# A shared expert's down product over 128 partitions instead of 64

## The chip, the cores and the metric

The kernel runs on one core of a Trainium2 chip. The metric is device time in microseconds (us) of one execution; where several are given, their median. A lower number is better.

## The reference, cut to what matters

The program computes a two-layer vision tower over 64 images of 197 tokens with 128 features: patch embedding, an attention, a mixture of experts, a gated Toeplitz mixer, and a second mixture of experts with a shared expert. The change lies in the last of these, which for every token computes (cut to its core):

```
shared_out = silu(x_flat @ shared_gate) * (x_flat @ shared_up) @ shared_down   # (n,64) @ (64,128)
probs = softmax(x_flat @ router)              # 8 experts, the 2 best are kept
y = (silu(x @ W_gate[e]) * (x @ W_up[e])) @ W_down[e]    # (n,64) @ (64,128) for each e
out = shared_out + sum_e combine[:, e] * y[e]
```

All experts have a hidden width of 64. Eight routed experts are therefore 512 hidden rows, which the kernel holds as four groups of 128 partitions (two experts in each); the shared expert is a fifth group of only 64 rows.

## The kernel before, in words

The last stage, `finish` (line 1797), takes the tokens in 33 units of six tokens times 64 images, that is 384 columns (`COL`), or three blocks of 128 rows (`NT = 3`). Each engine runs its own program, written out by hand in `step`, and they meet at semaphores. The steps are software pipelined. Step n does three things at once: `front` is unit n (output projection of the mixer, residual, layer norm, transposes "normT", router), `backs` is unit n-1 (the experts), and `lead` is unit n+1 (its inputs turned, "xsT", and its u product and mixed values turned). Steps -1, 0, 1 and the last two are written out; the ones between run in a loop whose body holds three steps. The experts of unit n-1 are thus computed in steps 1 to 33, so each of their lines runs 33 times.

TensorE (PE) works through a step in this order (lines 1999 to 2065): gate and up products of two groups (`gate_up`, L1986), the projection (L2008), gate and up of the third group, the turned routing weights `combT` (L2015), the shared expert's gate and up as one 128-row product "sh" (L1986), gate and up of the fourth group, the broadcast of the routing weights over the hidden rows "bc0" to "bc3" (L2022), the turned inputs of unit n+1 (L2028), then the down products that this case is about (L2034 and L1996), between them the transposes of the normed rows (L2041) and the router (L2049), and at the end the u product (L2058) and the mixed values (L2064).

The down products of a unit all accumulate in one PSUM bank "down", in three column ranges of 128. The hidden activations are the stationary operand, the down weights the moving one. The shared expert opens the sum (`start=j == 0`), then `down(0)` to `down(3)` add the four groups. Each float32 product is recorded as two weight loads (PEld) and two matmuls (PE), so L2034 has six of each in a step and every `down(i)` has six.

What the others do around this: ScalarE (ACT) applies silu to the gates (L2074, L2091); for the shared expert it writes partitions 64 to 127 of `gs`. VectorE (DVE) multiplies by the up product; for the shared expert (`shared`, L2139) it writes only partitions 64 to 127 of `gu[:, NC1, :]`, for PSUM's rows 64 to 127 hold its up product. VectorE then multiplies the four groups by their broadcast routing weights (L2204, "bc"), in the order 0 to 3, and `down(i)` waits for the i-th of these. Before that VectorE has computed the routing weights from GpSimd's (POOL's) exponential of the router's output (L1974), which takes more than 4 us. In `down(...)` and around it:

```
wait(pe, read, n - 1, "sh")             # L2032: before the shared product
wait(pe, read, n - 1, f"bc{i}")         # L1994: before down(i)
nc.tensor.matmul(psum("down")[:, j * D:(j + 1) * D], gu[:, i, j * D:(j + 1) * D], w["down"][:, i, :], ...)   # L1996
```

The weights `sdown` are an SBUF tensor of 128 partitions; a DMA in an earlier stage (line 1601) fills partitions 64 to 127. At the start of `finish`, POOL clears some constants (L1940 to L1946), waits for its five memsets through `cst`, copies the mixed values of unit 0 (`copy`, L1950) and adds a bias to its residual (L1954). VectorE also waits for `cst` once, before its first step.

Of the kernel before, what the change touches and what calls it, by code (L numbers as in the profile page):

```python
# [21 lines left out]
D = 128  # L22
# [32 lines left out]
def hold(eng, sem, value, passed):  # L55

    eng.wait_ge(sem, value)
    eng.sem_inc(passed, 1)
# [1521 lines left out]
E1, F1 = 8, 64  # L1580
NC1 = E1 * F1 // D
# [215 lines left out]
def finish(nc, t, keep, w, mixer, front):  # L1797
# [13 lines left out]
    with ExitStack() as ctx:  # L1811
# [12 lines left out]
        gu = l.sb("f_hidden", [D, NC1 + 1, COL])  # L1824
# [23 lines left out]
        staged, resb, cst, held = (l.sem(n) for n in ("f_staged", "f_res_bias", "f_const", "f_pool_held"))  # L1848
# [9 lines left out]
        def psum(s):  # L1858
            return bank[order.index(s) % nb]

        def take(pe, n, s):

            i = order.index(s) - nb
            while True:
                back = i // NS
                name, k = parts(order[i % NS])
                if name != "spare":
                    unit = n + back + ahead[name]
                    if not isinstance(n, int) or 0 <= unit < NU1:
                        pe.wait_ge(read[name], count[name] * unit + k + 1)  # L1870
                        return
                    if n + back < -1:
                        return
                i -= nb

        def wait(eng, sems, unit, s):

            name, k = parts(s)
            eng.wait_ge(sems[name], count[name] * unit + k + 1)

        def each_step(eng, step):

            step(-1, 2, -1, True, False, False)
            step(0, 0, 0, True, True, False)
            step(1, 1, 0, True, True, True)
            with eng.Fori(0, (NU1 - 3) // 3) as it:
                for r in range(3):
                    step(3 * it + r + 2, (r + 2) % 3, it + (r + 2) // 3, True, True, True)
            step(NU1 - 1, (NU1 - 1) % 3, (NU1 - 1) // 3, False, True, True)
            step(NU1, NU1 % 3, NU1 // 3, False, False, True)  # L1890
# [3 lines left out]
        with nc.Block() as block:  # L1894
# [43 lines left out]
            @block.gpsimd  # L1938
            def _(pool):
                nc.gpsimd.memset(cons[:, 0, :], EPS).then_inc(cst, 1)  # L1940
                nc.gpsimd.memset(cons[:, 1, :], -0.5).then_inc(cst, 1)
                nc.gpsimd.memset(cons[:, 2, :], 2.718281828459045).then_inc(cst, 1)
                nc.gpsimd.memset(split[:, :, :].bitcast(F32), 0.0).then_inc(cst, 1)
                for i in range(3):
                    pool.sem_inc(stored[i], 32)
                nc.gpsimd.memset(cons[:, 3, :], 0.0).then_inc(cst, 1)  # L1946
                pool.wait_ge(cst, 5)

                def copy(n):
                    nc.gpsimd.tensor_copy(stage[:, :, :], mixer[:, :, bass.ds(n * TU, TU)].rearrange("p c t -> p t c")).then_inc(staged, 1)  # L1950

                def bias(par, half):
                    pool.wait_ge(rin[par], 32 * half + 32)
                    nc.gpsimd.tensor_tensor(res[:, par, :, :], res[:, par, :, :], w["bo"][:, :].unsqueeze(1).broadcast_to([D, NT, D]), ALU.add).then_inc(resb, 1)  # L1954

                copy(0)
                bias(0, 0)

                def step(n, par, half, lead, front, backs):
                    if not front:  # L1960
                        return
                    pool.wait_ge(mvr, n + 1)
                    nc.gpsimd.tensor_tensor(vare[:, :], mv[:, :, 1], cons[:, 0, 0:NT], ALU.add).then_inc(veps, 1)
                    nc.gpsimd.tensor_tensor(nmean[:, :], cons[:, 3, 0:NT], mv[:, :, 0], ALU.subtract).then_inc(veps, 1)
                    pool.wait_ge(veps, 2 * n + 2)
                    nc.gpsimd.tensor_tensor(rstd[:, :], vare[:, :], cons[:, 1, 0:NT], ALU.pow).then_inc(rsr, 1)
                    pool.wait_ge(rsr, 2 * n + 1)
                    nc.gpsimd.tensor_tensor(shift[:, :], nmean[:, :], rstd[:, :], ALU.mult).then_inc(rsr, 1)
                    if lead:
                        hold(pool, filled["mixT"], 2 * n + 2, held)  # L1970
                        copy(n + 1)
                        bias((par + 1) % 3, half + (par + 1) // 3)
                    pool.wait_ge(lsr, n + 1)
                    nc.gpsimd.tensor_tensor(lexp[:, :, :].rearrange("p j e -> p (j e)"), cons[:, 2, :], lsub[:, :, :].rearrange("p j e -> p (j e)"), ALU.pow).then_inc(expr_, 1)  # L1974

                each_step(pool, step)

            @block.tensor
            def _(pe):
                def step(n, par, half, lead, front, backs):  # L1980
# [12 lines left out]
                    def down(i):  # L1993
                        wait(pe, read, n - 1, f"bc{i}")  # L1994
                        for j in range(NT):
                            x = nc.tensor.matmul(psum("down")[:, j * D:(j + 1) * D], gu[:, i, j * D:(j + 1) * D], w["down"][:, i, :], start=False, stop=i == NC1 - 1, skip_group_check=True)  # L1996
                        return x
# [32 lines left out]
                    if backs:  # L2030
                        take(pe, n, "down")
                        wait(pe, read, n - 1, "sh")  # L2032
                        for j in range(NT):
                            nc.tensor.matmul(psum("down")[:, j * D:(j + 1) * D], gu[F1:D, NC1, j * D:(j + 1) * D], w["sdown"][F1:D, :], start=j == 0, stop=False, skip_group_check=True)  # L2034
                        down(0)
                        down(1)
                    if front:
# [15 lines left out]
                    if lead:  # L2053
# [7 lines left out]
                        for h in range(2):  # L2061
# [3 lines left out]
                            x.then_inc(filled["mixT"], 1)  # L2065

                each_step(pe, step)

            @block.scalar
# [41 lines left out]

            @block.vector
            def _(v):
                v.wait_ge(cst, 5)

                def step(n, par, half, lead, front, backs):
                    u = n - 1
# [169 lines left out]
```

## Time and profile before

| | |
|---|---|
| Median of three runs | 1464.04 us (1462.13 to 1464.86) |
| Profiled execution | 1463.87 us, of which the profiled span is 1462.0 us |
| PE busy | 1335.1 us (91% of the span) |
| VectorE, ScalarE, GpSimd busy | 1036.2, 868.6, 564.5 us |
| First instruction of the last stage | 970.9 us from the span's start |
| L2034: matmuls, median of one | 198, 272 ns |
| L1996: matmuls, median of one | 792, 275 ns |

A matmul's recorded duration includes the time through the pipeline, so consecutive ones overlap: what a matmul costs is the distance from its start to the next one's start, not its duration. In the timeline, consecutive instructions of one line stand as one row with a count; its length runs from the first start to the last end. The distance between two matmuls in it is therefore (length minus the duration of one) divided by (count minus one). "idle before <-releaser" is shown only where the engine sat idle.

### The profile page before, as it was taken

The numbers are of one execution on the slowest core, as the hardware profiler recorded it, in microseconds if no ns is written. First come the engines' busy times: TensorE is split into PE (matmuls) and PEld (weight loads), VectorE is DVE, ScalarE is ACT, GpSimd is POOL, SyncE is SP. The second block draws the span as 40 slices with busy tenths as digits, with TensorE's granted clock in tenths as the row PEclk, the third lists the DMA queues.
The fourth block names the chain that finished last, engine by engine and source line by source line (L and its number), as shares of the span: only waits on it lengthen the run. The fifth ranks groups of instructions, "written<-read, shape, count | busy, mean of one in ns | idle before, by whom it ended". The sixth has DMA issues, their size and how long they took to land. (4 is left out here: it accounts for less than half of the span.)

```text
span 1462.0 us, 29356 instructions
## 1 busy us (share of the span) xinstructions
PE 1335.1 (91%) x8974; PEld 1154.7 (79%) x8974; DVE 1036.2 (71%) x3968; ACT 868.6 (59%) x2015; POOL 564.5 (39%) x684
## 2 busy tenths in 40 slices
PE   0989999999979998999997799969999999999998
PEld 0978999999766676666665577759999999999997
DVE  0566788889868888777775673227777777777776
ACT  1656877787655776877777794114444444444443
POOL 1122322233332554544645000015555555555553
PEclk9999999999779999999998899999999999999999
DMA  4422363313125044232322545740111111111110
GB/s 163 171 102 96 106 189 125 139 46 103 46 61 166 24 123 120 88 85 79 102 67 71 141 122 162 241 150 20 48 39 42 48 32 48 36 45 40 40 38 16
DMA packets 171413, 130.91 MB, mean 90 GB/s; under 512 B 10325, under 2 KB 166276, under 8 KB 168628
## 3 DMA queue, kind: packets, MB, share of 16 engines
q1 hardware_dynamic: 171316, 129.70, 29.7%
q8 instruction: 50, 0.82, 0.2%
q14 instruction: 47, 0.39, 0.1%
HBM read 96.87 MB, written 32.81 MB: 89 GB/s over the span
## 5 line engine op out<-in xcount | busy, mean ns | idle before, releaser
L1986 PE MATMUL ps_f<-f_xnT_parts,l_wide 128*128 128x384 f32 x891 | 180.9, 347 | 1.6 <-DVE f_h L2218 1.6
L1974 POOL TENSOR_TENSOR f_lexp<-f_consts,f_lsub 128x24 f32<-128x24 f32 x33 | 137.9, 4178 | 86.9 <-DVE f_lsub L2164 86.9
L1986 PEld LDWEIGHTS ps_f<-f_xnT_parts,l_wide 128*128 128x128 f32 x891 | 152.3, 190 | 4.8 <-issue 1.8
L1239 POOL TENSOR_TENSOR expert_rows_parts<-expert_rows,expert_rows_parts 98x512 fp32r<-98x512 f32 x64 | 82.8, 1294 | 157.6 <-ACT expert_rows_parts L1423 156.3
L2074 ACT ACTIVATE f_gate<-ps_f 128x384 f32<-128x384 f32 x132 | 65.0, 492 | 109.4 <-PE ps_f L1986 108.3
L591 PE MATMUL ps_tokens<-pixelsT,patch_wT 112*128 112x224 f32 (+1 forms) x560 | 118.3, 358 | 1.3 <-ACT pixelsT L749 1.1
L1996 PE MATMUL ps_f<-l_down,f_hidden 128*128 128x128 f32 x792 | 110.2, 283 | 0.0
L591 PEld LDWEIGHTS ps_tokens<-pixelsT,patch_wT 112*128 112x128 f32 (+1 forms) x560 | 102.2, 191 | 3.2 <-ACT pixelsT L749 1.3
L1283 PE MATMUL ps_e_ring<-expert_hidden,e_w 128*128 128x392 f32 x256 | 95.9, 498 | 6.2 <-ACT expert_hidden L1400 6.2
L1996 PEld LDWEIGHTS ps_f<-l_down,f_hidden 128*128 128x128 f32 x792 | 96.0, 192 | 4.1 <-DVE f_hidden L2204 0.2
L1276 PE MATMUL ps_e_hidden<-expert_in,e_w 128*128 128x392 f32 x256 | 96.7, 506 | 1.0 <-DVE expert_in L1500 1.0
L1300 PE MATMUL ps_e_ring<-expert_rows_parts,onehot 98*99 98x256 f32 x512 | 77.9, 298 | 19.9 <-issue 12.4
L1400 ACT ACTIVATE expert_hidden<-ps_e_hidden,e_bias_cols 128x392 f32<-128x392 f32 x128 | 67.9, 584 | 47.0 <-PE ps_e_hidden L1276 47.0
L1300 PEld LDWEIGHTS ps_e_ring<-expert_rows_parts,onehot 98*99 98x99 f32 x512 | 68.1, 175 | 26.0 <-issue 16.0
L1283 PEld LDWEIGHTS ps_e_ring<-expert_hidden,e_w 128*128 128x128 f32 x256 | 46.9, 189 | 47.7 <-issue 20.0
L1707 PE MATMUL ps_v<-toeplitz,mixer_values 99*64 99x198 f32 (+1 forms) x1024 | 76.1, 295 | 6.7 <-ACT mixer_values L1779 1.9
L514 POOL TENSOR_TENSOR ln_var_eps<-ln_meanvar,ln_eps 99x4 f32<-99x4 f32 x64 | 13.1, 205 | 174.3 <-DVE ln_meanvar L910 174.3
L1418 ACT ACTIVATE expert_rows<-ps_e_ring,slot_gate 98x128 f32<-98x128 f32 x256 | 72.9, 366 | 11.7 <-PE ps_e_ring L1291 10.1
L2135 DVE TENSOR_TENSOR f_hidden<-ps_f,f_gate 128x384 f32<-128x384 f32 x132 | 72.7, 550 | 8.5 <-PE ps_f L1986 3.0
L1276 PEld LDWEIGHTS ps_e_hidden<-expert_in,e_w 128*128 128x128 f32 x256 | 49.9, 198 | 36.4 <-issue 4.4
L578 PE MATMUL ps_pixelsT<-ident,pixels_cut 112*112 112x112 f32 (+1 forms) x560 | 67.2, 270 | 12.1 <-POOL attn_weights L502 7.6
L1707 PEld LDWEIGHTS ps_v<-toeplitz,mixer_values 99*64 99x64 f32 x1024 | 59.9, 136 | 23.1 <-DMA toeplitz<-scratch_apad 14.5
(235 smaller groups left out, 3444.3 us busy)
## 6 DMA issues: line engine op xcount, KB each, us to landing
pixels<-in_x SPq DMA_DIRECT2D x24, 1200.5 KB
toeplitz<-scratch_apad SPq DMA_DIRECT2D x128, 153.1 KB
wanted_tokens<-scratch_slots SPq DMA_DIRECT2D x16, 606.4 KB
scratch_h<-front_rows SPq DMA_DIRECT2D x8, 792.0 KB
scratch_xn<-xn SPq DMA_DIRECT2D x8, 792.0 KB
xn_rows<-scratch_xn SPq DMA_DIRECT2D x8, 792.0 KB
h_rows<-scratch_h SPq DMA_DIRECT2D x8, 792.0 KB
front_rows<-scratch_xs SPq DMA_DIRECT2D x16, 396.0 KB
```

What stands on the lines that cost most here:

```text
L591: x = nc.tensor.matmul(pO[:, 0:2 * ROWS], wT[0:n * PX, c, :], xT[0:n * PX, u % 2, c, :], start=c == 0, stop=c == len(CH) - 1)
L1239: nc.gpsimd.tensor_tensor(vp[:, b % 2, :, 1, :], vr_[:, b % 2, :, :], vp[:, b % 2, :, 0, :].bitcast(F32), ALU.subtract).then_inc(vlr, 1)
L1276: x = nc.tensor.matmul(hid[2 * (e % 2) + c][:, 0:GI * KTOP], w1[:, e, c * D:(c + 1) * D], ex[:, e, :, :].rearrange("p b k -> p (b k)"), st ...
L1283: x = nc.tensor.matmul(slot(f"out{e}")[:, 0:GI * KTOP], w2[:, e, c, :], hm[:, e % 2, c, :], start=c == 0, stop=c == 1)
L1300: x = nc.tensor.matmul(slot(f"spread{b}")[0:TP, q * 2 * D:(q + 1) * 2 * D], hot[:, b, j, q * TP:(q + 1) * TP], vp[:, b % 2, j, :, :].rearr ...
L1400: x = nc.scalar.activation(hm[:, e % 2, c, :], hid[2 * (e % 2) + c][:, 0:GI * KTOP], ACT.Gelu, bias=bcol[:, c, e:e + 1])
L1418: x = nc.scalar.activation(vr_[:, b % 2, j, :], slot(f"rows{b}")[0:SLOT2, j * D:(j + 1) * D], ACT.Copy, scale=slot_gate[:, bass.ds(c, 1)])
L1707: x = nc.tensor.matmul(o, mixer[0:TP, u * CPU + k, (2 * q + h) * B:(2 * q + h + 1) * B], toep[:, r, h, k, 0:SP - q * TP], start=q == 0, st ...
L1974: nc.gpsimd.tensor_tensor(lexp[:, :, :].rearrange("p j e -> p (j e)"), cons[:, 2, :], lsub[:, :, :].rearrange("p j e -> p (j e)"), ALU.pow ...
L1986: x = nc.tensor.matmul(psum(s)[:, 0:COL], w["wide"][:, a, c], xnp[:, b, :], start=p == 0, stop=p == 2)
L1996: x = nc.tensor.matmul(psum("down")[:, j * D:(j + 1) * D], gu[:, i, j * D:(j + 1) * D], w["down"][:, i, :], start=False, stop=i == NC1 - 1 ...
L2135: nc.vector.tensor_tensor(gu[:, i, :], psum(f"up{i}")[:, 0:COL], gs[:, i, :], ALU.mult).then_inc(read["up"], 1)
```

## The change

Two memsets are added at the start of the stage, both on POOL. They clear the partitions 0 to 63 that nothing wrote before: of the shared expert's hidden activations (384 columns) and of its down weights (128 columns). The two waits on `cst` go from 5 to 7. The shared expert's down product then takes all 128 partitions of both operands; the lower half adds zeros. It remains at its place, directly ahead of the first expert group's product. The number of matmuls and of their columns is as before.

```diff
@@ pool, start of finish
                 nc.gpsimd.memset(cons[:, 3, :], 0.0).then_inc(cst, 1)
-                pool.wait_ge(cst, 5)
+                nc.gpsimd.memset(gu[0:F1, NC1, :], 0.0).then_inc(cst, 1)
+                nc.gpsimd.memset(w["sdown"][0:F1, :], 0.0).then_inc(cst, 1)
+                pool.wait_ge(cst, 7)
@@ tensor, the shared expert's down product
                         for j in range(NT):
-                            nc.tensor.matmul(psum("down")[:, j * D:(j + 1) * D], gu[F1:D, NC1, j * D:(j + 1) * D], w["sdown"][F1:D, :], start=j == 0, stop=False, skip_group_check=True)
+                            nc.tensor.matmul(psum("down")[:, j * D:(j + 1) * D], gu[:, NC1, j * D:(j + 1) * D], w["sdown"][:, :], start=j == 0, stop=False, skip_group_check=True)
@@ vector
-                v.wait_ge(cst, 5)
+                v.wait_ge(cst, 7)
```

## Rows read from the trace of the kernel before

**Rows 1.** The profile's first line.

```profile
span 1462.0 us, 29356 instructions
```

**Rows 2.** Two stretches, PE alone: stretch, length, busy (matmuls), granted clock, DMA share, GB/s.

```profile
1447.30:1450.80 3.50, 3.50 (x13) 0.51 0.30 56
1000.00:1436.00 436.00, 436.00 (x3076) 1.00 0.17 40
```

**Rows 3.** All instructions of a line: ns min/median/max, first and last start, forms.

```profile
L2034 PE MATMUL ps_f<-l_sdown,f_hidden x198: 272/272/373, 1000.6 to 1455.0; 64*128 64x128 f32 x198
  issue: 5.7, 33
...
L1996 PE MATMUL ps_f<-l_down,f_hidden x792: 275/275/377, 1001.5 to 1457.9; 128*128 128x128 f32 x198
...
L2204 DVE TENSOR_TENSOR f_hidden<-f_hidden,ps_f x132: 544/547/555, 1000.4 to 1455.9; 128x384 f32<-128x384 f32 x132
```

**Rows 4.** Timeline of the ninth run, TensorE: start, length, instruction.

```profile
1113.71 0.49 PE L2028 MATMUL ps_f<-ident,front_rows 128*128 128x128 f32 x3
1114.13 0.74 PEld L2034 LDWEIGHTS ps_f<-l_sdown,f_hidden 64*128 64x128 f32 x6 [0.17 <-issue]
1114.13 0.93 PE L2034 MATMUL ps_f<-l_sdown,f_hidden 64*128 64x128 f32 x6
1114.99 1.41 PEld L1996 LDWEIGHTS ps_f<-l_down,f_hidden 128*128 128x128 f32 x12
1114.99 1.60 PE L1996 MATMUL ps_f<-l_down,f_hidden 128*128 128x128 f32 x12
...
1116.44 0.49 PE L2041 MATMUL ps_f<-ident,f_xn 128*128 128x128 f32 x3
...
1116.76 0.83 PE L1996 MATMUL ps_f<-l_down,f_hidden 128*128 128x128 f32 x6
```

**Rows 5.** Timeline of the ninth and tenth run, the other engines.

```profile
1114.07 1.95 DVE L2204 TENSOR_TENSOR f_hidden<-f_hidden,ps_f 128x384 f32<-128x384 f32 x4
1114.09 1.27 ACT L2098 ACTIVATE f_xn<-f_h,f_shift,f_rstd 128x128 f32<-128x128 f32 x3 [0.90 <-POOL f_shift L1968]
...
1119.17 4.18 POOL L1974 TENSOR_TENSOR f_lexp<-f_consts,f_lsub 128x24 f32<-128x24 f32 x1 [2.61 <-DVE f_lsub L2164]
...
1128.28 1.95 DVE L2204 TENSOR_TENSOR f_hidden<-f_hidden,ps_f 128x384 f32<-128x384 f32 x4
```

**Rows 6.** Timeline of the eleventh run; stretches that end within it cut the counts.

```profile
1133.39 4.18 POOL L1974 TENSOR_TENSOR f_lexp<-f_consts,f_lsub 128x24 f32<-128x24 f32 x1 [2.63 <-DVE f_lsub L2164]
...
1142.60 1.48 DVE L2204 TENSOR_TENSOR f_hidden<-f_hidden,ps_f 128x384 f32<-128x384 f32 x3
1143.36 0.82 PE L1996 MATMUL ps_f<-l_down,f_hidden 128*128 128x128 f32 x5
```

**Rows 7.** Timeline of the second run.

```profile
1015.06 1.95 DVE L2204 TENSOR_TENSOR f_hidden<-f_hidden,ps_f 128x384 f32<-128x384 f32 x4
1015.67 0.97 PEld L1996 LDWEIGHTS ps_f<-l_down,f_hidden 128*128 128x128 f32 x8 [0.19 <-DVE f_hidden L2204]
```

**Rows 8.** Timeline of the start of the last stage.

```profile
971.08 0.42 POOL L1943 MEMSET f_split<- 128x384 f32 x1
...
971.62 1.47 POOL L1950 COPY f_mixed<-mixer_values 128x768 f32<-128x768 f32 x1
...
978.54 0.41 PE L2064 MATMUL ps_f<-ident,f_mixed 128*128 128x128 f32 x1
```

**Rows 9.** Timeline of the last step.

```profile
1446.22 0.55 DVE L2218 TENSOR_TENSOR f_h<-ps_f,f_h 128x384 f32<-128x384 f32 x1
...
1446.92 0.94 PE L1986 MATMUL ps_f<-f_xnT_parts,l_wide 128*128 128x384 f32 x3 [1.63 <-DVE f_h L2218]
...
1454.46 1.95 DVE L2204 TENSOR_TENSOR f_hidden<-f_hidden,ps_f 128x384 f32<-128x384 f32 x4
...
1455.25 2.94 PE L1996 MATMUL ps_f<-l_down,f_hidden 128*128 128x128 f32 x24
```

## The prediction

> **What bounds the kernel now.** I read the page first, for where the span goes: of 1462.0 us [rows 1] the last stage has what lies behind some 971 [rows 8], about a third. Then the busy time by stretches, to see which engine bounds that stage: over 436 us in its middle TensorE is busy for every one of them, at a granted clock of 1.00 [rows 2]. In this stretch time that TensorE does not spend is time gained, as long as nobody whom TensorE waits for was about to be late. Third, the timeline of one step, since "busy" includes matmuls that merely overlap: what matters is the distance from one start to the next. Last, the same step on VectorE and GpSimd, to see how close behind TensorE they are.
>
> The distances inside a run of equal matmuls: for the third group, 128 partitions, six in 0.83 us of which the last lasts 0.275, so (0.83 - 0.275) / 5 = 0.111 us each [rows 3, 4]. The three 128-partition transposes of L2041 take 1116.76 - 1116.44 = 0.32 us to the next group's start, 0.107 to 0.11 each. Against this the surroundings of the shared product are slow in two places [rows 4]:
>
> - Going in: the three transposes of L2028 take 1114.13 - 1113.71 = 0.42 us to the first shared matmul, 0.10 more than the three of L2041. The weight load, which elsewhere runs under the matmul before it, here comes with 0.17 us of idle time before it, put down to issue; there are 33 such times, 5.7 us in all [rows 3].
> - Right after: the six shared matmuls spread over 0.93 - 0.272 = 0.66 us from first to last start, where five distances of 0.111 are 0.555: 0.10 more. The first lasts up to 373 ns, not 272 [rows 3], as if its load stood in the open.
> - Going out: from the first shared start to the first of group 0 it is 1114.99 - 1114.13 = 0.86 us, six distances of 0.111 and the 0.10 just counted make 0.77, so 0.09 to 0.10 more.
> - Right after that: twelve matmuls of group 0 and 1 have 1.60 - 0.275 = 1.325 us between first and last start against 11 x 0.111 = 1.22: again 0.10. The first lasts up to 377 ns.
>
> The same in one line: from the last start of L2028 (1113.71 + 0.49 - 0.27 = 1113.93) to the last of the twelve (1114.99 + 1.60 - 0.275 = 1116.315) are 2.385 us for 18 distances that would be 2.00. The excess is 0.385 us, half at each edge of the 64-partition group. Within the group, and within every 128-partition group, there is none.
>
> **The change part by part.** The forms say that only L2034 works on 64 partitions [rows 3]; its neighbours have 128. I take the excess as the price of going from one to the other: before the array may be loaded for the new height, the matmuls in flight leave it. With equal heights both edges vanish and the six matmuls run at the 0.111 us of L1996, whose shape they then have. Number, columns and type stay, so nothing is added on TensorE. Bounds: nothing gained (the excess belongs to something else at that place), and 0.385 x 33 = 12.7 us.
>
> The Trainium skill agrees on the kind of cost: TensorEngine Tiling (Array Packing), Key Properties, says that a change of tiling mode, unlike a change of tile, drains the engine. It gives no price; the rows do.
>
> What is late next? Group 0's loads need the first product of VectorE's L2204, since it is their stationary operand. In the ninth run this is written at 1114.07 + 0.547 = 1114.62 and group 0 starts at 1114.99, a margin of 0.37 us [rows 3 to 5]. The edge in and the one after it (0.195) and the edge out (0.09) come before that start, 0.284 together; 0.101 comes after it. So group 0 would start 0.284 earlier with a margin of 0.083. How much does it need? In the second run TensorE did wait for this very product, and its load began 1015.67 - (1015.06 + 0.547) = 0.06 us after it [rows 7]. That is enough here. But every third run is tighter: in the eleventh, 1143.36 - (1142.60 + 0.547) = 0.21 [rows 6]. There group 0 can start only 0.15 earlier, and the gain is 0.15 + 0.10 = 0.25. VectorE does not get earlier by itself within a step: from GpSimd's exponential to that product it is 1128.28 + 0.547 - 1119.17 = 9.66 us [rows 5], in the eleventh run 9.76 [rows 6], with little idle time inside, and the exponential follows the router, which follows group 0: 1119.17 - 1114.99 = 4.18 us. So the loop that would bound next has 9.66 + 0.06 + 4.18 - 0.10 = 13.80 us; TensorE's own step, 1133.39 - 1119.17 = 14.22 less 0.385, has 13.835. They nearly meet.
>
> The normed rows for the transposes are done at 1114.09 + 1.27 = 1115.36, and L2041 starts at 1116.44 [rows 4, 5]: 1.08 us of margin, no limit. Group 1 follows group 0 by six matmuls (0.67 us) while VectorE's products follow each other by (1.95 - 0.547) / 3 = 0.47, so it is never tighter than group 0.
>
> The sum, with the runs counted in the whole trace: of the 29 runs from the third to the 31st, 20 are like the ninth (margins 0.36 to 0.39) and nine like the eleventh (0.20 to 0.21). 20 x 0.385 = 7.70; 9 x 0.25 = 2.25. The first run has margin enough, 0.385. The second gains only what lies behind the start of group 0, 0.10. The last has 1455.25 - 1455.01 = 0.24 of margin: 0.18 + 0.10 = 0.28 [rows 9]. The 32nd lies between the second and the last, and I take the middle, 0.19. Together 10.9 us. Another hand-over from VectorE to TensorE, ahead of the last step, took 1446.92 - (1446.22 + 0.55) = 0.15 us [rows 9]. If group 0 needs that much behind its operand and not 0.06, the runs give 20 x 0.32 + 9 x 0.16 + 0.385 + 0.10 + 0.10 + 0.19 = 8.6.
>
> The two memsets: 64x384 and 64x128 on GpSimd. The trace has one of 128x384 at 0.42 us [rows 8]; the two together cost between nothing (they run beside each other as the small ones do) and 2 x 0.42. I take 0.5. Behind them on GpSimd waits the copy of the mixed values, which ended at 971.62 + 1.47 = 973.09 and is wanted by TensorE at 978.54 [rows 8]: 5.4 us of cover, also for 0.84. VectorE waits for the same two, and its first work of the stage is on TensorE's first transposes, which wait for a DMA. Cost nothing; without that cover 0.5 us, once. No DMA and no queue is touched.
>
> Own time of the profiled execution: 1463.87 (span 1462.0 and 1.87 around it). Less 10.9 it is 1453.0; the median of the runs is 0.17 higher, so 1453.2 us.
>
> **The rivals.**
>
> *A. The cost is a wait, not the height.* The shared product stands behind a semaphore wait (L2032), group 0 behind another (L1994). If the 0.19 us at each edge were what a wait costs, the change gains nothing: 1464.0. For it: the idle time is put down to issue [rows 3]. Against it: L2041 also stands behind a wait and has no excess at all; nor has group 2 behind its own [rows 4]. A half truth, that only the edge out or only the edge in goes, gives 33 x 0.19 = 6.4 less, 1457.6.
>
> *B. The hidden loads come into the open, slower.* If a load for 128 rows could not run under a matmul on the same rows, while one for 64 rows can, every one of the six would take the 0.21 us of the exposed first one in place of 0.11: 6 x 0.10 - 0.385 = +0.22 us per step, x 33 = +7.1, 1471.1. It decides from the fourth exposed load on. Against it stand the twelve loads of group 0 and 1, 1.41 us long beside 1.60 us of matmuls on the same 128 rows [rows 4]. The Trainium skill states such a rule: TensorE: Matmul & The Clock Gate, Part 3, says that weight loads overlap matmuls in flight only when their row groups differ. This trace disagrees, 0.111 us per load and matmul.
>
> *C. The clock.* In the last step TensorE ran 3.50 us at a granted 0.51, the 1.2 GHz level, after an idle gap [rows 2]. Shifted by 11 us this gap may or may not lower the clock: at most half of 3.50 comes or goes, 1.75 us. It widens the range and does not change the sign.
>
> *D. VectorE's loop takes more of the gain*, as with the 0.15 us above: 8.6 less, 1455.4.
>
> **How the numbers follow.** The height is the cause and both edges go: 0.85, of which 0.60 near 1453.2 and 0.25 near 1455.4 (D). Half goes: 0.06. Nothing goes (A): 0.06. Slower (B or its like): 0.03. The range runs from the full 12.7 with a clock stretch gone (1464.0 - 12.7 - 1.2 = 1450.1) to the half gain, 1457.6, rounded to 1458.0; it leaves out A, B and a little of the rest. About 0.2%, 2.9 us, is what a measurement of this kernel can tell from no change. Faster by more: 0.91. Within: 0.06. Slower: 0.03.
>
> **What would show it.** In the changed trace L2034 has the form 128*128 with 128x128; its first matmul lasts about 275 ns, no "issue" idle time stands ahead of its loads; L2028 to L2034 and the first to the last of L2034 take 0.33 and 0.56 us; L1996's twelve take 1.50 in length where no wait for VectorE precedes them. The busy stretch's step shrinks from 14.2 to about 13.85 us, and new idle time of TensorE's loads, released by L2204, shows up in every third step. If the excess stays with equal heights, A was right; if the loads of L2034 stand 0.2 us apart, B; if the step stays near 13.9 with waits in all steps, D.

## The result, and the profile after

The changed kernel takes 1454.66 us in the median (1451.82 to 1458.52), beside 1465.67 us (1462.13 to 1468.34) for the kernel before in the same series; the ratio is 0.9932, 95% interval 0.9916 to 0.9947. That is 10.0 us less by the ratio (7.8 to 12.3). The forecast was 1453.2 us and 10.9 less; the kernel before stood at 1464.04 us when it was made, 1.6 lower than in this series. A second series of both gave 0.9931 (0.9913 to 0.9950).

The profiled execution took 1452.03 us, 11.84 less than the one of before. Not all of this is the change: the last stage begins at 968.28 us, not 970.92, after stages that are the same in both kernels. The rest by stretches, from the starts of the shared product:

| stretch of the last stage | before | after | less |
|---|---|---|---|
| its start to the first run | 29.68 | 29.79 | -0.11 |
| first to third run | 28.41 | 28.04 | 0.37 |
| third to 31st run | 397.37 | 389.93 | 7.44 |
| 31st to 33rd run | 28.00 | 26.59 | 1.41 |
| 33rd run to the end | 7.65 | 7.56 | 0.09 |
| all | 491.11 | 481.91 | 9.20 |

All instructions of the shared product and of the groups' products, as in [rows 3]:

```profile
L2036 PE MATMUL ps_f<-l_sdown,f_hidden x198: 270/275/276, 998.1 to 1443.2; 128*128 128x128 f32 x198
...
L1998 PEld LDWEIGHTS ps_f<-l_down,f_hidden x792: 185/192/193, 998.6 to 1446.0; 128*128 128x128 f32 x198
...
  DVE f_hidden L2206: 1.7, 9
```

Both edges are gone from the shared product: the longest of its 198 matmuls lasts 276 ns, not 373, and no idle time stands ahead of its loads. In their place TensorE's loads for the groups wait nine times for VectorE, 1.7 us in all; four shorter gaps of 0.07 to 0.14 us ahead of group 0 are not in this count. The ninth run, to be laid beside [rows 4, 5]:

```profile
1109.42 0.49 PE L2030 MATMUL ps_f<-ident,front_rows 128*128 128x128 f32 x3
...
1109.64 0.75 PEld L2036 LDWEIGHTS ps_f<-l_sdown,f_hidden 128*128 128x128 f32 x6
1109.74 0.83 PE L2036 MATMUL ps_f<-l_sdown,f_hidden 128*128 128x128 f32 x6
1109.75 1.95 DVE L2206 TENSOR_TENSOR f_hidden<-f_hidden,ps_f 128x384 f32<-128x384 f32 x4
...
1110.36 1.42 PEld L1998 LDWEIGHTS ps_f<-l_down,f_hidden 128*128 128x128 f32 x12
1110.41 1.55 PE L1998 MATMUL ps_f<-l_down,f_hidden 128*128 128x128 f32 x12
```

The three transposes take 0.32 us to the shared product, the six shared matmuls (0.83 - 0.275) / 5 = 0.111 us each, and group 0 starts 0.67 us after the shared product's start. But the twelve matmuls of groups 0 and 1 have 1.55 us where an undisturbed dozen would have 1.22 + 0.275 = 1.50. Their first load starts at 1110.36, 0.06 us after VectorE's product at 1109.75 + 0.55 = 1110.30, and only 0.05 us ahead of its matmul, where an undisturbed load has 0.10 to 0.11 (1109.64 to 1109.74 for the shared product). The load waited, although the row shows no idle time. The eleventh run, beside [rows 6], where the wait also moves the matmul:

```profile
1137.46 0.83 PE L2036 MATMUL ps_f<-l_sdown,f_hidden 128*128 128x128 f32 x6
1137.64 1.48 DVE L2206 TENSOR_TENSOR f_hidden<-f_hidden,ps_f 128x384 f32<-128x384 f32 x3
1138.24 0.86 PEld L1998 LDWEIGHTS ps_f<-l_down,f_hidden 128*128 128x128 f32 x7
```

Here the load starts 0.05 us behind its operand (1137.64 + 0.55 = 1138.19), and group 0 begins 0.78 us after the shared product, not 0.67.

The start, beside [rows 8]: the memsets take 0.41 and 0.20 us, the copy behind them ends at 970.94, and TensorE wants it at 975.90.

```profile
968.85 0.41 POOL L1947 MEMSET f_hidden<- 64x384 f32 x1
969.21 0.20 POOL L1948 MEMSET l_sdown<- 64x128 f32 x1
969.47 1.47 POOL L1952 COPY f_mixed<-mixer_values 128x768 f32<-128x768 f32 x1
...
975.90 1.05 PE L2066 MATMUL ps_f<-ident,f_mixed 128*128 128x128 f32 x4
```

Since runs differ by several us ahead of the last stage, the experiments are read by the **step**: the distance between the first shared matmul of the fifth and of the 29th run, divided by 24. The **last step** is the distance from the 32nd run to the 33rd. For the kernel before and the changed one:

```profile
1057.39 0.93 PE L2034 MATMUL ps_f<-l_sdown,f_hidden 64*128 64x128 f32 x6
...
1397.93 0.93 PE L2034 MATMUL ps_f<-l_sdown,f_hidden 64*128 64x128 f32 x6
```

```profile
1053.89 0.83 PE L2036 MATMUL ps_f<-l_sdown,f_hidden 128*128 128x128 f32 x6
...
1388.08 0.83 PE L2036 MATMUL ps_f<-l_sdown,f_hidden 128*128 128x128 f32 x6
```

340.54 / 24 = 14.189 us before, 334.19 / 24 = 13.925 after: 0.264 us less in each step, where the two edges held 0.385.

The new step can be added up from the mean of these 24 runs in the trace. From the start of GpSimd's exponential to the end of VectorE's weighing of group 0 it is 9.70 us, from there to group 0's first load 0.05, from this load to the next exponential 4.175, together 13.925. The last term is the same whether the load starts 0.05 us ahead of its matmul (0.055 + 4.120 in the ninth run) or with it (0.001 + 4.175 in the eleventh), so a load that stands bare, with no matmul running over it, costs its 0.10 us in this loop too. In the kernel before, the second term has 0.32 us: TensorE comes that much after its operand.

### The profile page after: what moved, and what is told of

Read it like the earlier page. It is cut to its first block and busy times, and to the rows that moved or that the text cites. A ratio compares the mean times of both kernels' runs of the same rounds, so it can differ in the third digit from the quotient of the medians.

```text
span 1450.2 us, 29358 instructions
## 1 busy us (share of the span) xinstructions
PE 1321.7 (91%) x8974; PEld 1150.2 (79%) x8974; DVE 1035.6 (71%) x3968; ACT 867.5 (60%) x2015; POOL 564.5 (39%) x686
## 5 line engine op out<-in xcount | busy, mean ns | idle before, releaser
L1707 PEld LDWEIGHTS ps_v<-toeplitz,mixer_values 99*64 99x64 f32 x1024 | 59.9, 137 | 23.4 <-DMA toeplitz<-scratch_apad 13.9
```

The lines of the kernel that those rows point to most:

```text
L1707: x = nc.tensor.matmul(o, mixer[0:TP, u * CPU + k, (2 * q + h) * B:(2 * q + h + 1) * B], toep[:, r, h, k, 0:SP - q * TP], start=q == 0, st ...
```

## The experiments

Theory V: the two edges cost 0.385 us and are gone, but VectorE's weighing of group 0 now sets every step, and keeps 0.12 us of it. Rival P: TensorE still sets the step. Theory E, against W: the edges come from the change between 64 and 128 partitions, not from the wait or the place.

| kernel | step, us | last step, us | ratio to before (95%) |
|---|---|---|---|
| before | 14.189 | 14.13 | 1 |
| before, again | 14.194 | 14.12 | single execution |
| changed | 13.925 | 13.03 | 0.9932 (0.9916 to 0.9947) |
| changed, second series | 13.933 | 13.05 | 0.9931 (0.9913 to 0.9950) |
| changed, again | 13.933 | 13.09 | single execution |
| changed, early weighing | 13.812 | 12.94 | 0.9915 (0.9896 to 0.9935) |
| before, early weighing | 14.199 | 14.11 | 1.0001 (0.9987 to 1.0015) |
| before with the memsets | 14.195 | 14.12 | 0.9999 (0.9988 to 1.0010) |
| changed, small memset | 13.935 | 13.09 | 0.9947 (0.9925 to 0.9968) |
| before, small memset | 14.206 | 14.13 | 0.9996 (0.9983 to 1.0009) |
| changed, extra sum | 14.010 | 13.16 | 0.9965 (0.9950 to 0.9979) |
| before, extra sum | 14.198 | 13.15 | 1.0027 (1.0002 to 1.0053) |
| changed, group 1 on 64 | 14.277 | 13.42 | 1.0014 (1.0000 to 1.0029) |
| before, group 0 on 64 | 14.211 | 14.23 | 0.9995 (0.9978 to 1.0012) |

**The changed kernel once more.** The expectation:

> The changed kernel once more, beside the variants. Theory V (VectorE's first weighing bounds every step now): 8 to 9 us under the kernel before in the last stage, the rest of any difference from the stages ahead and the clock. Rival P (TensorE still sets the step, the gain is the full price of the two edges): 12 us under. Step of the loop 13.92 us by V, 13.81 by P.

The step repeats to 0.01 us. V's 13.92 had been read from the first profile of this same kernel, so this is a repeat and no test of V; the tests are the runs below. The last stage is 7.7 us under that of the kernel before, not 8 to 9, for in this execution its start took 31.00 us to the first run and not 29.68, at a mean granted clock of 0.72 and not 0.77.

**Early weighing.** The weighing of group 0 goes ahead of the fourth group's up product on VectorE, in the changed kernel and in the one before (`weighed(i)` is the body of the loop below, its definition is left out here):

```diff
                         up(2)
                         shared()
+                        wait(v, read, u, "up2")
+                        weighed(0)          # waits for bc0, multiplies, as in the loop below
                         up(3)
                         wait(v, read, u, "up3")
-                        for i in range(NC1):
-                            wait(v, filled, u, f"bc{i}")
-                            nc.vector.tensor_tensor(gu[:, i, :], gu[:, i, :], psum(f"bc{i}")[:, 0:COL], ALU.mult).then_inc(read["bc"], 1)
+                        for i in range(1, NC1):
+                            weighed(i)
```

> The changed kernel, with VectorE's weighing of group 0 ahead of the product of the fourth group (L2135), not behind it: group 0 is ready some 0.59 us earlier. Theory V: the step falls from 13.92 to about 13.81 us, 3.5 us under the changed kernel; group 0's first matmul is followed by the second at 0.111 us and not 0.16 to 0.21. Rival P: no difference to the changed kernel.

> The kernel before with the same reordering on VectorE alone. Theory V: there TensorE reached group 0 0.2 to 0.39 us after its operand was there, so nothing is gained, under 0.5 us (only the second step waited). Rival: the reordering is a gain by itself, 3 to 4 us as in the changed kernel.

The changed kernel's step falls to 13.812 us. The early weighing and what follows it, with TensorE in the same run:

```profile
1108.60 0.56 DVE L2202 TENSOR_TENSOR f_hidden<-f_hidden,ps_f 128x384 f32<-128x384 f32 x1
...
1109.16 0.83 PE L2036 MATMUL ps_f<-l_sdown,f_hidden 128*128 128x128 f32 x6
...
1109.72 1.42 PEld L1998 LDWEIGHTS ps_f<-l_down,f_hidden 128*128 128x128 f32 x12
1109.83 1.50 PE L1998 MATMUL ps_f<-l_down,f_hidden 128*128 128x128 f32 x12
```

Group 0's operand is there 0.67 us ahead of its first matmul, its load runs hidden 0.11 us ahead, and the dozen has its undisturbed 1.50 us. The step is now the 14.189 less 0.385 that the edges were worth, within 0.01. In every third run the dozen has 1.54 us and not 1.50, for there group 1's operand comes 0.04 us late; spread over three runs this is that 0.01. In the kernel before the same edit does nothing (14.199). So the edit frees what the change had run into, and is no gain by itself. With 0.9915 it has the lowest ratio of all; its interval overlaps that of the changed kernel, so that the two are told apart by the step and not by the whole time: 0.12 x 33 = 4 us.

**The memsets alone.** The matmul takes the upper 64 partitions again; the memsets and waits for 7 stay.

> The two memsets and the two waits for 7 alone, the shared product still over 64 partitions. Both theories: 0, within 0.5 us, since the copy behind them is wanted 5 us later. If the cover were gone: 0.5 us slower.

Step and ratio are those of the kernel before, as expected. But the step cannot show a cost that falls once, and the ratio's interval (1.8 us down, 1.5 up) is wider than the 0.5 us in question. The traces can: with the memsets the copy ends 2.66 us after the stage's start, without them 2.17, and TensorE wants it 7.2 us or more after it in every profile. From the stage's start to its first run it is 29.5 to 29.8 us in the three profiles with the memsets and 29.7 to 30.1 in the five without in which the mean granted clock was 0.77 there. In the other six, five with the memsets and one without, it is 31.0 to 31.5 us, at 0.72 down to 0.62. So the memsets cost nothing that shows, and this difference of 1 to 2 us goes with the clock; whether it came oftener with the memsets by chance is open.

**A small memset on VectorE**, as a measured delay of the weighing (the declaration of `spare` is left out in this cut and the next):

```diff
                         up(3)
+                        nc.vector.memset(spare[:, :], 0.0)      # 128x96
                         wait(v, read, u, "up3")
```

> The changed kernel with one small memset (128x96, into a tile that nobody reads) on VectorE ahead of its weighing of group 0; it should cost VectorE some 0.1 us. Theory V (that weighing bounds every step of the changed kernel): the step grows by the whole of what the memset delays it, about 0.1 us, 3 us in all over the changed kernel. Rival P (TensorE has margin): nothing.

> The kernel before with the same memset. Theory V: there is 0.15 to 0.3 us of margin ahead of group 0 in all steps but the second, so the step stays at 14.19 us, whatever the memset costs up to 0.15 us. Rival (VectorE's work is on the path anyway, by another hand-over): the step grows as in the changed kernel.

Inconclusive. The memset lasts 138 ns, but runs from 1112.61 to 1112.75, while the product before it ends at 1112.64 and the weighing behind it starts at 1112.67 (ninth run, changed kernel): from GpSimd's exponential to the end of the weighing it is some 0.01 us more than without, 0.03 at most, and 0.17 in the fourth run alone. The steps grow by 0.00 to 0.02. So the delay was made longer:

```diff
                         up(3)
+                        nc.vector.tensor_tensor(spare[:, :], ident[:, :], ident[:, :], ALU.add)    # 128x128
                         wait(v, read, u, "up3")
```

> The changed kernel with one extra sum of two 128x128 tiles on VectorE ahead of its weighing of group 0 (the memset of the earlier run delayed the weighing by only 0.01 us, so it told nothing). From VectorE's rows this should delay the weighing by 0.1 to 0.15 us. Theory V: the step of the changed kernel, 13.93 us, grows by just that delay. Rival P: it stays.

> The kernel before with the same extra sum. Theory V: the weighing comes as much later, but TensorE has 0.15 us of margin above what it needs in every third step and 0.3 in the others, so the step stays at 14.19 to 14.21 us. Rival: it grows as in the changed kernel.

The changed kernel with the extra sum; its loads now start bare in every run:

```profile
1115.02 0.28 DVE L2204 TENSOR_TENSOR f_spare<-ident 128x128 f32<-128x128 f32 x1
...
1115.13 0.83 PE L2037 MATMUL ps_f<-l_sdown,f_hidden 128*128 128x128 f32 x6
1115.22 1.94 DVE L2208 TENSOR_TENSOR f_hidden<-f_hidden,ps_f 128x384 f32<-128x384 f32 x4
1115.82 1.41 PEld L1999 LDWEIGHTS ps_f<-l_down,f_hidden 128*128 128x128 f32 x12
1115.82 1.60 PE L1999 MATMUL ps_f<-l_down,f_hidden 128*128 128x128 f32 x12
```

From the exponential to the end of the weighing it is 9.73 to 9.77 us, and 9.84 to 9.85 in every third run, in both kernels: 0.08 more than without, where 0.1 to 0.15 had been expected. The changed kernel's step grows by 0.077 to 0.085 us, depending on which of its three profiles it is laid beside; the one before grows by 0.004 to 0.009. In the changed kernel VectorE's delay is TensorE's delay in full, in the one before it is swallowed: that is V, measured by a dose. The whole time of the kernel before with the extra sum is 0.27% up all the same (4 us, 0.3 to 8); its trace shows 1.0 us of that, once, between the first and the third run, where group 0's load waited in the first run too. The other 3 us are not in this trace, and their cause is open; the interval reaches down to 0.3.

**Group 1 over 64 partitions, in the changed kernel** (the output lacks half of group 1), and **group 0 over 64, in the kernel before** (it lacks half of group 0):

```diff
-                            x = nc.tensor.matmul(psum("down")[...], gu[:, i, j * D:(j + 1) * D], w["down"][:, i, :], ...)
+                            k = slice(F1 if i == 1 else 0, D)        # i == 0 in the other
+                            x = nc.tensor.matmul(psum("down")[...], gu[k, i, j * D:(j + 1) * D], w["down"][k, i, :], ...)
```

> The changed kernel, with the down product of group 1 taken over the upper 64 partitions alone (half of its sum is left out); its neighbours have 128. Theory E (the cost is the change of height, 0.19 us at each of two edges): the step grows from 13.92 to 14.31 us, 12.7 us over the changed kernel and some 4 over the one before. Rival W (the cost belonged to the wait and the place of the shared product): nothing, 13.92. On the clock in the last step: if it falls there to the 1.2 GHz level only because of half-height work, it falls again; if it is chance, it may do either.

> The kernel before, with the down product of group 0 over the upper 64 partitions too (half of its sum is left out), so that shared product and group 0 are one stretch of 64 between two of 128. Theory E: still two edges, the step stays at 14.19 us; group 0's first matmul follows the shared one at 0.112 us and group 1's first stands behind the second edge. Rival (each product over 64 partitions costs by itself): 14.57 us, 12.7 us slower.

The first, with group 1 between two neighbours of 128:

```profile
1117.84 0.83 PE L2037 MATMUL ps_f<-l_sdown,f_hidden 128*128 128x128 f32 x6
...
1118.51 1.74 PE L1999 MATMUL ps_f<-l_down,f_hidden 128*128 128x128 f32 x12
...
1120.18 0.55 PE L2044 MATMUL ps_f<-ident,f_xn 128*128 128x128 f32 x3
```

The edges are back at another place: the dozen has 1.74 us in place of 1.55, and the transposes behind it have 0.55 in place of 0.49. The step is 14.277, 0.35 us more than the changed kernel's; 0.385 was expected. The rows give it: 0.19 in the dozen, 0.09 from its last start (1118.51 + 1.74 - 0.27 = 1119.98) to the transposes' first, which is 0.20 and not 0.11, and 0.06 in the transposes, where a product loses 0.10. W had said nothing would change. By the ratio the whole is 2.1 us above the kernel before (0 to 4.2), where some 4 were expected. The second, with shared product and group 0 both on 64:

```profile
1117.53 0.93 PE L2035 MATMUL ps_f<-l_sdown,f_hidden 64*128 64x128 f32 x6
...
1118.30 1.70 PE L1997 MATMUL ps_f<-l_down,f_hidden 64*128 64x128 f32 x12
1119.84 0.49 PE L2042 MATMUL ps_f<-ident,f_xn 128*128 128x128 f32 x3
```

Group 0 follows the shared product after 1118.30 - 1117.53 = 0.77 us, which is the 0.67 of six matmuls and the 0.10 behind the first edge: there is no edge between the two. The second edge lies within the dozen now. The step is 14.211, that of the kernel before within 0.02, where a price per product of 64 partitions asks for 14.57. (Group 0 starts 0.09 us earlier here, and in every third run its load comes 0.05 us late; that is the 0.02.) E stands. Not tried: two products of 64 on different halves, a group on the lower half, other types than float32.

**The clock in the last step**, with the two kernels profiled once more:

> The changed kernel once more, for the clock in the last step. So far its kind kept the 2.4 GHz level after the last idle gap in all five profiles (last step 13.0 us) and the kernel before and its kind lost it in all five (14.1 us). If this is bound to the kernel: 13.0 again. If it is chance: either.

> The kernel before once more, for the same question. If bound to the kernel: last step 14.1 us with a stretch at the 1.2 GHz level. If chance: 13.0 or 14.1.

The stretches of the changed kernel with its last idle gap and behind it, as in [rows 2], and of the kernel before in its later profile:

```profile
1434.00:1436.50 2.50, 0.87 (x7) 1.00 0.00 0
1436.50:1442.00 5.50, 5.11 (x31) 1.00 0.19 36
```

```profile
1443.50:1447.50 4.00, 3.84 (x14) 0.61 0.27 49
```

TensorE's gap ahead of the first product in the last step is 1.63 us in all 14 profiles, as in [rows 9]. At the gap's end, or at most 0.8 us behind it, the granted clock fell to the 1.2 GHz level in six of seven profiles of the kernel before and its variants; in the seven of the changed kernel and its variants it did not, up to the 33rd run. The exception is the kernel before with the extra sum:

```profile
1449.00:1455.00 6.00, 5.14 (x30) 1.00 0.18 33
```

Its last step took 13.15 us, not 14.12. So the fall is worth 1.0 us and is not bound to the 64-partition product: this kernel kept the clock with it, as did the changed kernel with group 1 on 64. The cause was not found. The traces do show that the gap does not come at the same time: it began 451.6 to 452.4 us after the clock had risen for good in the six that fell, 452.9 us in the exception, 440.4 to 448.0 and once 454.6 us in the changed kernel and its variants. So the fall may hang on when the gap comes, which the length of the steps shifts, and need not be bound to the kernel.

## Why the prediction was right, and where it was not

- **The price of the edges was right**, 0.385 us a step, and so was its cause. The signs named for it came: the form, the 0.32 and 0.56 us, the 276 ns, no idle time ahead of the shared product's loads. The step of about 13.85 us did not come; D's sign did, a step near 13.9 with a late load in all runs but the first. The two runs with a group on 64 partitions moved the edges with it, and with VectorE out of the way the step came to 13.812, where 14.189 less 0.385 is 13.804. Rival A, the wait, is out, for the waits are all still there. Rival B is out: the 128-partition loads run hidden at 0.111 us.
- **The margin ahead of group 0 was mis-sized.** The text took 0.06 us as enough from VectorE's product to the first matmul. That number was from the second run of the kernel before, where the load is not hidden anyway, because it stands behind the edge [rows 7]. Once the edge is gone, a load belongs 0.10 us ahead of its matmul, and still starts no sooner than 0.05 to 0.06 behind its operand. So 0.16 us is needed. The ninth run had 0.08 left by the text's own account, the eleventh -0.07. Every run but the first is short, not every third. In the text's own loop, 9.66 + 0.06 + 4.18 - 0.10 = 13.80, the failing term is the 0.10 taken off for the bare load: where VectorE sets the loop, the load starts with its operand, and the 0.10 us stays in. Without that deduction, and with 9.70 as the mean over three runs (every third has 9.76), the loop gives 9.70 + 0.05 + 4.175 = 13.925, which is the measured step. TensorE's own step was taken from one of 14.22 us where the mean is 14.19.
- **Rival D is what happened.** It took 0.15 us, from another hand-over, and gave 8.6 us for the whole. Its terms for the third to the 30th run, 19 x 0.32 and 9 x 0.16, are 7.5; measured were 7.44. The likeliest case had 19 x 0.385 and 9 x 0.25, 9.6, for the same stretch: 2.1 us too much. D had been given 0.25, the likeliest case 0.60.
- **That the likeliest number came out near is in part luck.** The clock stayed up in the last step, 1.0 us (rival C, inside the range but not in the number). The stage lost 9.2 us, about 8.2 of it by the change's own steps. By the ratio the whole lost 10.0, with an interval of 2.2 either way that holds both 8.6 and 10.9.
- **The memsets cost nothing that shows**, as forecast: they hold up the copy by the forecast 0.5 us, 4.5 us or more ahead of TensorE's need.

## What to carry to other kernels

A product over fewer partitions than its neighbours is not cheaper for it here, and it costs twice, on entering and on leaving; filling it up with zeros, or putting small ones on the same partitions next to each other, saves one such pair. Before counting a gain on a busy engine, compute each hand-over's margin after the change, and take the need from a place where the load is hidden: the operand has to be there a whole load's lead (0.10 us) and a hand-over (0.06 us) ahead of the matmul. Where a gain comes out short by a constant in each step, move the late operand's producer forward; here one reordered instruction gave back 0.12 us a step, and in the kernel before it gave nothing (14.199 beside 14.189 us).

## What the runs showed of the hardware

- Going from 128 partitions to 64 and back costs 0.19 us at each edge: 0.09 us until the first load may start, and 0.10 because that load then stands bare. Between two products of 64 on the same upper half there is no edge. The Trainium skill (TensorEngine Tiling (Array Packing), Key Properties) says that a change of tiling mode drains TensorE; the 0.09 us fits that, and no run here shows what the engine does in it.
- A late load can cost without any idle time in the profile: the matmul ahead of it is still counted as busy. It shows only in the distance from load to matmul, 0.05 us in place of 0.11, and in a dozen of 1.55 us in place of 1.50. The profile counts nine waits, but the load started 0.05 us behind its operand in 32 of the 33 runs.
- An instruction of 138 ns on VectorE, put between two of which the second waits for the first, delayed the second by 0.01 us; it ran beside the last 0.03 us of the first and beyond the second one's start. One of 0.28 us delayed it by 0.08.
- The chain of waits does not tell which engine sets a step where two loops are this close. For the changed kernel it gives

```profile
issue 16%; POOL 14%; PE 1%; DVE 1%; POOLq 1%; DMA 0%; ACT 0%; SPq 0%; DVEq 0%
```

  and for the one with early weighing, where TensorE sets the step, nearly the same:

```profile
issue 15%; POOL 14%; PE 1%; DVE 1%; POOLq 1%; DMA 0%; ACT 0%; SPq 0%; DVEq 0%
```
